# Attention scores computed in both orientations instead of turning the probabilities

## The edit

The scores are computed twice. First as before, queries on the partitions: VectorE adds the mask and takes the extremes, ScalarE makes exponentials only for their sums and puts them over the scores. Then `tr` turns the extremes of all 8 heads of a batch, `rows_hi` and `rows_lo` split them in two parts, and the DMA `mx` puts these below the queries' stack as rows 96 and 97, against rows of -1 in the keys' stack. `st` multiplies keys by queries over 98 rows and gives the scores turned, with the extreme taken off; `tmask` adds the turned mask and `expT` writes the turned exponentials to SBUF. `turn`, `turn2` and `pT` are gone. The inverses are turned as 8 rows (`tri`), copied (`rows`) and spread over the partitions by eight DMAs (`inv`) in place of `inverse_wide`, `spread` and `sc`. The stacks are filled by chunk, each part by one DMA of 128 partitions (columns of Wq and Wk are permuted on the host for it), in two halves with semaphores of their own. Keys and queries are projected one after the other into the first score bank, values into it after the last head's mask. The last pair uses stacks too; its first batch, not its second, works beside in the gated buffers. The order lists of all engines are new.

```diff
-        q_stack, k_stack = sb("q_stack", [STACK, HEADS_PER_CHUNK, C, N], f32r), sb(
-            "k_stack", [STACK, HEADS_PER_CHUNK, C, N], f32r)
+        q_stack, k_stack = (sb(name, [STACK + TOPS, C, HEADS_PER_CHUNK, N], f32r)
+                            for name in ("q_stack", "k_stack"))
...
+            def flip_bank_of(self, h):
+                return self.flip_bank if h % 2 == 0 else self.score_bank[1]
...
-            def stack(dst, source, order, part, stacked):
+            def stack(stacks, source, c, order, part, stacked):
                 for p in [p for p, of in enumerate(order) if of == part]:
-                    for r in range(HEADS_PER_CHUNK):
-                        rows = slice(r * HEAD_DIM, (r + 1) * HEAD_DIM)
-                        sp.dma_start(dst[p * HEAD_DIM:(p + 1) * HEAD_DIM, r, :, :].bitcast(f32),
-                                     source[part == "lo"][rows, :, :].bitcast(f32)).then_inc(stacked, 16)
+                    sp.dma_start(stacks[c][p * HEAD_DIM:(p + 1) * HEAD_DIM].bitcast(f32),
+                                 source[part == "lo"][:, c, :].bitcast(f32)).then_inc(stacked[c], 16)
...
+                    if name == "mx":
+                        sp.wait_ge(L.top_lo_made, at(1, 0))
+                        for rows, m, heads in L.q_tops:
+                            sp.dma_start(rows.bitcast(f32), L.top[m][heads, :].bitcast(f32)).then_inc(L.tops_stacked, 16)
...
-                if name == "turn" and h > 0:
-                    wait_ge(pe, L.probsT_made, at(HEADS, h - 1))
-                if name in ("turn", "turn2"):
-                    n = 0 if name == "turn" else 1
-                    wait_ge(pe, L.probs_made, at(HEADS * C, h * C + n))
-                    for m in range(C):
-                        last = nc.tensor.matmul(
-                            L.turn_bank[:, m * N + n * P:m * N + (n + 1) * P],
-                            L.probs[:, h % 2, n, m * P:(m + 1) * P], ident[:],
-                            is_transpose=True, start=True, stop=True)
+                if name == "tr":
+                    wait_ge(pe, L.masked, at(HEADS * C, HEADS * C - 1))
+                    wait_ge(pe, L.flip_masked, at(HEADS, -2))
+                    for n in range(C):
+                        last = nc.tensor.matmul(L.flip_bank[0:HEADS, n * P:(n + 1) * P],
+                                                L.stat[b][:, n, 0, :], ident[:],
+                                                is_transpose=True, start=True, stop=True)
+                    last.then_inc(L.tops_turned, 1)
+                if name == "st":
+                    if h == 0:
+                        pe.wait_ge(L.minus_set, 16 * (HEADS_PER_CHUNK if L is main else C))
+                        pe.wait_ge(L.tops_stacked, batch * (16 * len(L.q_tops)))
+                    if h == 1:
+                        wait_ge(pe, L.masked, at(HEADS * C, HEADS * C - 1))
+                    if h >= 2:
+                        wait_ge(pe, L.flip_masked, at(HEADS, h - 2))
+                    queries, keys = L.query(h), L.key(h)
+                    for n in range(C):
+                        last = nc.tensor.matmul(L.flip_bank_of(h)[:, n * N:(n + 1) * N],
+                                                keys[:, n * P:(n + 1) * P], queries,
+                                                start=True, stop=True)
+                    last.then_inc(L.flipped, 1)
...
-                if name == "pT":
-                    act.wait_ge(L.probs_turned, head)
+                if name == "expT":
+                    act.wait_ge(L.flip_masked, head)
                     wait_ge(act, L.mixed, at(GROUPS, h // HEADS_PER_CHUNK - GROUPS))
-                    copy(flat(L.probsT[h]), L.turn_bank[:], L.probsT_made)
+                    nc.scalar.activation(flat(L.probsT[h]), L.neg_flipped[:, h % 2].rearrange("p c n -> p (c n)"),
+                                         ACT.Exp, scale=-1.0).then_inc(L.probsT_made, 1)
...
+                if name == "tmask":
+                    dve.wait_ge(L.flipped, head)
+                    wait_ge(dve, L.probsT_made, at(HEADS, h - 2))
+                    nc.vector.tensor_tensor(L.neg_flipped[:, h % 2].rearrange("p c n -> p (c n)"),
+                                            L.flip_bank_of(h)[:], flat(maskT), ALU.add).then_inc(L.flip_masked, 1)
```

More of the change, by code:

```diff
@@ L40 @@
 TENSOR_ORDER = in_order("""
[L41 to L50, removed]
@@ new lines @@
+    rh_hi:01 z_tanh:00 expT:15+2 expT:16+2 z_tanh:01 expT:17+2 cand:00 cand:01 hT_hi:00 exp:00+1
+    hT_hi:01 h_hi:00 h_hi:01 exp2:00+1 exp:01+1 exp2:01+1 oT_hi:10+2 exp:02+1 exp2:02+1 a_hi:10 a_hi:11
+    exp:03+1 exp2:03+1 exp:04+1 exp2:04+1 exp:05+1 r_tanh:10 exp2:05+1 exp:06+1 r_tanh:11 exp2:06+1
+    exp:07+1 rows_hi:00+1 rh_hi:10 exp2:07+1 z_tanh:10 rh_hi:11 z_tanh:11 rows:00+1 x1T_hi:10+1 cand:10
+    expT:00+1 cand:11 hT_hi:10 k_hi:10+1 hT_hi:11 expT:01+1 expT:02+1 h_hi:10 h_hi:11 q_hi:10+1
@@ L89 @@
[L89 to L93, removed]
@@ L272, in build @@
         side = Lane("_side")
-        side.score_bank, side.turn_bank, side.mix_bank = gate_bank[0:2], gate_bank[2], gate_bank[3]
-        side.x1T, side.qT = (half(aT_hi, 0), half(aT_lo, 0)), (half(aT_hi, 1), half(aT_lo, 1))
-        side.kT, side.oT_parts = (half(rhT_hi, 0), half(rhT_lo, 0)), (half(rhT_hi, 1), half(rhT_lo, 1))
-        side.v_sb, side.inverse_wide = half(kept, 0), half(kept, 1)
-        side.spread_sb, side.oT = half(move, 0), half(move, 1)
-        side.neg_scores, side.probs = four(r_tanh), four(z_tanh)
+        side.score_bank, side.flip_bank, side.mix_bank = gate_bank[0:2], gate_bank[2], gate_bank[3]
+        side.x1T, side.qT = (half(h_hi, 0), half(h_lo, 0)), (half(h_hi, 1), half(h_lo, 1))
+        side.kT, side.oT_parts = (half(hT_hi, 0), half(hT_lo, 0)), (half(hT_hi, 1), half(hT_lo, 1))
+        side.q_stack = [one_chunk(t) for t in (aT_hi, aT_lo)]
+        side.k_stack = [one_chunk(t) for t in (rhT_hi, rhT_lo)]
+        side.q_tops = [(t[STACK + m:STACK + m + 1], m, slice(c * HEADS_PER_CHUNK, (c + 1) * HEADS_PER_CHUNK))
+                       for m in range(TOPS) for c, t in enumerate(side.q_stack)]
+        side.v_sb, side.spread_sb, side.oT = half(kept, 0), half(move, 0), half(move, 1)
+        side.neg_scores, side.neg_flipped = four(r_tanh), four(z_tanh)
+        side.stat = [sb("stat_side", [P, C, 2, HEADS])]
+        side.top = tuple(t[0:HEADS, 0, :] for t in side.oT_parts)
+        side.inverse_rows = half(kept, 1)[0:HEADS, 0, :]
         side.probsT = [half(t, n) for t in (hT, rhT, x_in, xT_in) for n in range(2)]
@@ L324, in first, with last_pair @@
             return isinstance(i, int) and i == 0
-        def stacked(j):
-            return not (isinstance(j, int) and j == PAIRS - 1)
+        def last_pair(j):
+            return isinstance(j, int) and j == PAIRS - 1
         def pairs_of(k):
@@ L428, in body @@
+                        wait_ge(sp, L.flipped, at(HEADS, (c + 1) * HEADS_PER_CHUNK - HEADS - 1))
+                        stack(L.q_stack, L.qT, c, Q_PARTS, "lo", L.q_stacked)
                     if name == "k_sh":
                         sp.wait_ge(L.k_hi_made, at(1, 0))
-                        stack(k_stack, L.kT, K_PARTS, "hi", k_stacked)
+                        stand_alone(sp)
+                        wait_ge(sp, L.flipped, at(HEADS, (c + 1) * HEADS_PER_CHUNK - HEADS - 1))
+                        if L is side:
+                            sp.dma_start(side.k_stack[c][STACK:STACK + TOPS].bitcast(f32),
+                                         k_stack[STACK:STACK + TOPS, c].bitcast(f32)).then_inc(side.minus_set, 16)
@@ new lines, in body @@
+                    if name == "inv":
+                        sp.wait_ge(L.inverse_rows_made, at(1, 0))
+                        stand_alone(sp)
+                        wait_ge(sp, L.oT_made, at(1, -1))
+                        for h in range(HEADS):
+                            of, g = divmod(h, HEADS_PER_CHUNK)
+                            sp.dma_start(L.spread_sb[g * HEAD_DIM:(g + 1) * HEAD_DIM, of, :],
+                                         L.inverse_rows[h:h + 1, :].unsqueeze(1).to_broadcast([1, HEAD_DIM, N]),
+                                         ).then_inc(L.inverse_spread, 16)
@@ L546, in attention @@
                     pe.wait_ge(x1_made, nth(j, 1, 0))
-                    wait_ge(pe, L.masked, at(HEADS * C, -C * b - 1))
+                    wait_ge(pe, L.v_made, at(1, -1))
                     for c in range(C):
@@ L556, in attention @@
                 if name == "q":
-                    pe.wait_ge(L.x1T_hi_made, batch)
-                    pe.wait_ge(L.x1T_lo_made, batch)
-                    wait_ge(pe, L.masked, at(HEADS * C, -1))
+                    pe.wait_ge(L.k_lo_made, batch)
                     for c in range(C):
-                        last = product(L.score_bank[1][:, c * N:(c + 1) * N], w_s["wq"],
-                                       (L.x1T[0], L.x1T[1]), columns(c), whole)
```

(97 more changed lines are left out.)

219 lines of the change are left out of this document (134 added, 85 removed).

## What the kernel has to compute

```python
h = x                                       # 32 x 256 x 256, float32
for _ in range(3):
    a = adj @ h                             # in_mat and out_mat are both adj
    av = concat([a, a])
    z = sigmoid(av @ w3.T + h @ u3.T + ...)
    r = sigmoid(av @ w4.T + h @ u3.T + ...)
    hv = tanh(av @ w5.T + (r * h) @ u5.T + ...)
    h = (1 - z) * h + z * hv
x1 = layernorm(x + h)
q, k, v = (x1 @ W + b split in 8 heads of 32 for W, b in (Wq, bq), (Wk, bk), (Wv, bv))
scores = q @ k.T / sqrt(32) + (1 - adj) * -1e9        # 256 x 256 for each head
out = softmax(scores) @ v
y = layernorm(x1 + out @ Wo + bo)
```

## The kernel as it stood

| what | before |
|---|---|
| median of 3 runs | 1369.39 us (1364.12 to 1369.94) |
| the profiled execution | 1362.71 us, span 1360.9 us |
| TensorE busy | 1329.7 us, 98% |
| VectorE busy | 909.5 us, 67% |
| ScalarE busy | 898.4 us, 66% |
| GpSimd busy | 410.7 us, 30% |
| mean granted TensorE clock | 0.996 |

### One profiled run, no edit

The page is one execution under the profiler, slowest core; times in us unless marked ns, Lnnn a source line. Parts: engine busy times, 40 slices in busy tenths (PEclk is TensorE's granted clock), DMA queues, the critical chain, the costliest instruction groups (busy, mean ns, idle before and its releaser), DMA issues.

```text
span 1360.9 us, 28318 instructions
## 1 busy us (share of the span) xinstructions
PE 1329.7 (98%) x8832; PEld 1128.7 (83%) x8832; DVE 909.5 (67%) x2485; ACT 898.4 (66%) x2183; POOL 410.7 (30%) x390
## 2 busy tenths in 40 slices
PE   7989999999999999999999999999999999999987
PEld 5778888888888888888888888888888888888876
DVE  5455767666686666677666686666767667676677
ACT  4537767576776756777577675767767577675766
POOL 2322342234232332333224322332333223422311
PEclk9999999999999999999999999999999999999989
DMA  5021122321213222132321213212132221223200
GB/s 177 2 70 48 24 72 55 86 55 33 68 39 85 54 48 67 29 79 54 85 52 25 71 44 85 54 40 67 31 85 54 72 54 29 71 53 85 54 8 25
DMA packets 65986, 77.82 MB, mean 57 GB/s; under 512 B 13472, under 2 KB 42912, under 8 KB 65952
## 3 DMA queue, kind: packets, MB, share of 16 engines
q1 hardware_dynamic: 65952, 77.39, 22.2%
HBM read 21.77 MB, written 8.39 MB: 22 GB/s over the span
## 4 chain that ended last, share of the span: by engine, by line
PE 91%; DVE 1%; ACT 1%; issue 1%; POOLq 0%; POOL 0%; DVEq 0%; ACTq 0%
PE gate_bank L463 56%; PE turn_bank L616 8%; PE score_bank L463 6%; PE mix_bank L632 5%; PE score_bank L598 4%; PE turn_bank L463 3%; PE gate_bank L533 3%; PE mix_bank L463 3%; PE score_bank L551 1%; PE turn_bank L646 1%; ACT stage L761 0%; ACT z_tanh L761 0%; ACT probsT L677 0%; DVE stage L962 0%; DVE hT L883 0%
## 5 line engine op out<-in xcount | busy, mean ns | idle before, releaser
L1046 POOL TENSOR_TENSOR rhT_lo<-rhT,rhT_hi 128x512 fp32r<-128x512 f32 x96 | 122.8, 1293 | 689.6 <-ACT rhT_hi L677 689.4
L761 ACT ACTIVATE stage<-stage,neg_max 128x256 f32<-128x256 f32 x496 | 246.4, 500 | 68.3 <-DVE neg_max L962 68.3
L962 DVE CUSTOM_DVE_ANT_0 stage<-score_bank,mask 128x256 f32<-128x256 f32 x496 | 188.8, 421 | 83.5 <-PE score_bank L598 52.7
L463 PE MATMUL gate_bank<-aT_hi,w_hi 128*128 128x512 f32 x576 | 233.1, 405 | 0.7 <-ACT aT_hi L677 0.7
L463 PE MATMUL gate_bank<-aT_hi,w_lo 128*128 128x512 f32 x576 | 227.6, 395 | 0.0
L463 PE MATMUL gate_bank<-aT_lo,w_hi 128*128 128x512 f32 x576 | 178.5, 395 | 0.0
L677 ACT ACTIVATE probsT<-turn_bank 128x512 f32<-128x512 f32 x248 | 147.4, 594 | 29.4 <-PE turn_bank L616 23.4
L616 PE MATMUL turn_bank<-ident,stage 128*128 128x128 f32 x992 | 156.6, 275 | 4.2 <-ACT probsT L677 4.2
L616 PEld LDWEIGHTS turn_bank<-ident,stage 128*128 128x128 f32 x992 | 118.1, 141 | 27.9 <-issue 9.1
L876 DVE SCALAR_TENSOR_TENSOR move<-z_tanh,gate_bank 128x512 f32<-128x512 f32 x96 | 65.9, 686 | 105.1 <-ACT gate_bank L725 105.1
L463 PEld LDWEIGHTS gate_bank<-aT_lo,w_hi 128*128 128x128 f32 x576 | 107.1, 188 | 25.0 <-DVE aT_lo L793 0.3
(11 more groups left out here) (194 smaller groups left out, 3212.2 us busy)
## 6 DMA issues: line engine op xcount, KB each, us to landing
k_stack<-kT_hi SPq DMA_DIRECT2D x240, 64.0 KB, 2.0
q_stack<-qT_hi SPq DMA_DIRECT2D x240, 64.0 KB, 2.0
xT_in<-xT SPq DMA_DIRECT2D x34, 256.0 KB, 3.2
x_in<-x SPq DMA_DIRECT2D x34, 256.0 KB, 3.8
out<-y SPq DMA_DIRECT2D x32, 256.0 KB, 2.2
k_stack<-kT_lo SPq DMA_DIRECT2D x120, 64.0 KB, 2.0
q_stack<-qT_lo SPq DMA_DIRECT2D x120, 64.0 KB, 2.0
stage<-w4T SPq DMA_DIRECT2D x1, 512.0 KB, 7.0
```

The source lines that it names most:

```text
L463: last = nc.tensor.matmul(psum, left_at(left[l], c), right_at(right[r], c), start=(start and n == 0), stop=(stop and n == wanted[-1]), ski ...
L761: nc.scalar.activation(L.probs[:, h % 2, n, :], L.neg_scores[:, h % 2, n, :], ACT.Exp, scale=-1.0, bias=neg_max[b][:, h, n:n + 1], accum_o ...
L962: nc.vector.tensor_tensor_reduce(out=L.neg_scores[:, h % 2, n, :], in0=L.score_bank[h % 2][:, n * N:(n + 1) * N], in1=mask[:, n, :], scale ...
L1046: nc.gpsimd.tensor_tensor(rhT_lo[:, c, :], rhT[:, c, :], rhT_hi[:, c, :].bitcast(f32), ALU.subtract).then_inc(rh_lo_made, 1)
```

## Timing with the edit

Faster: a run takes 1.4% less time than it did.

The kernel went from 1366.91 us (median of 4 runs, 1364.12 to 1369.94) to 1348.43 us (median of 4, 1347.24 to 1349.29): ratio 0.9864, 95% interval 0.9835 to 0.9892. The gain of 1.4% is clear of the spread of the runs, but it is less than the 2% from which a kernel is called faster here, so of the three outcomes it is the one called the same. The profiled execution took 1348.22 us, with a span of 1346.3 us.

The account below looks back on a forecast made before the run. The prediction took TensorE, busy for 98% of the span, to bound the kernel. 1369 us less 50 for cheaper heads, plus 5 of waits and 10 at the end, gave 1334 us, with a range of 1308 to 1365 us.

Parts of the forecast that it names:

- save 0.20 us a head: In each head's turning: two matmuls replacing four transposes save 0.13 to 0.20 us, 31 to 50 us over 248 heads.
- new waits in the steady pairs: In the steady pairs: 5 us allowed for waits at the new step between the two sets of scores.
- the step between the two sets of scores: Maxima turned, split and moved by DMA; claimed to lie behind other products in steady pairs, with 5 us of waits allowed.
- the end behind the last pair's layer norm: In the last pair, where nothing hides the new step: 10 us longer, from masked additions and transfers.
- VectorE's masked additions: In the last pair: 16 additional masked additions, less the 8 copies VectorE does there now, cost 5 us.
- the transfers behind stacks, maxima and inverses: In the last pair: these transfers, with nothing to hide them, cost another 5 us or so.
- The forecast's way to the other side: VectorE, at 80%, holds TensorE 3 us or more in each of 16 pairs: about 1385 us; chance of slower 0.12.

## Afterwards

### Why the prediction was right in direction and 14 us too low

The forecast was a gain of 35 us; the kernel gained 18.5 us between the medians, about half of it. The time lies in the forecast's range, but the gain stays under 2%, the outcome called the same, to which the forecast gave a chance of 0.10 against 0.78 for faster.

The main cause of the measured gain is TensorE's work. The forecast said that TensorE bounds the kernel, and that two matmuls of 0.24 us in place of four transposes of 0.44 us save 0.20 us a head. This held: TensorE's busy time per pair of batches fell by 3.2 us, which is 16 heads of 0.20 us, and with the four transposes put back as additional work TensorE's work grew by 6.35 us a pair (0.40 us a head), the pair got 5.55 us longer and the kernel took 1433.62 us. Over the 15 pairs between the first layer norm and the last the gain in work is 48 us; the forecast had 50 over 248 heads, which is 48 over the 240 of these pairs.

Two terms were mis-sized. For new waits in the steady pairs the forecast allowed 5 us, since the step between the two sets of scores lies behind other products. That step did lie hidden; another did not. All DMAs go through SyncE's one queue, in order, and the eight that spread one batch's inverses stand straight ahead of the next batch's stacks, so that the first scores wait some 0.7 us a pair for their last part. TensorE's idle time grew from 0.2 to 1.1 us a pair, 14 us in all, of which moving those eight DMAs behind half of the stacks alone gave back 0.71 us a pair: 1337.84 us instead of 1348.43, with nothing left out. Another 0.3 us a pair is a new wait for VectorE's first layer norm; it stayed with the masked additions cut short, and its cause was not tried. The forecast priced the transfers for the end only, and never laid the queue's order beside the order of the products.

For the end behind the last pair's layer norm the forecast allowed 10 us, 5 for VectorE's masked additions and 5 for the transfers behind stacks, maxima and inverses; it got 18.2 us longer (54.0 to 72.2). The transfers are the term that was too small. In the chain of waits of this end SyncE's issues and the landing of what they moved hold 31 of the 72.2 us; the two longest pieces are the landings of the last stack and of the last inverses:

```profile
1297.90 6.87 DMA aT_lo<-h_lo
1330.67 4.93 DMA stage<-inverse_rows
```

For the masked additions no cost is shown: with the turned mask cut to 16 of 512 columns alone the end stayed at 73.0 us. With the last stacks not filled alone it fell to 66.5 us, no further, since TensorE then stood for 3.77 us for VectorE's work on the batch before; with the short mask, the unfilled stacks and no spreading of the last pair's inverses it fell to 60.1 us. The windows of the end show where the time went. After the change, from the last variance to the first score of the last pair, from there to the last product with the values, and to the end:

```profile
1274.10:1296.60 22.50, 15.39 (x100) 13.25 (x100) 17.61 (x46) 12.40 (x30) 1.73 (x2) 0.86 0.51 87
1296.60:1333.60 37.00, 31.65 (x206) 22.75 (x206) 28.32 (x97) 28.44 (x87) 3.24 (x3) 0.67 0.69 63
1333.60:1346.30 12.70, 4.22 (x28) 3.71 (x24) 7.08 (x19) 0.95 (x2) 1.50 (x2) 0.67 0.23 66
```

And the same three stretches before:

```profile
1306.90:1322.90 16.00, 13.62 (x97) 11.50 (x97) 8.95 (x26) 7.87 (x19) 1.01 (x1) 0.79 0.05 17
1322.90:1350.40 27.50, 27.36 (x257) 21.70 (x256) 23.43 (x92) 22.51 (x77) 3.22 (x3) 1.00 0.02 6
1350.40:1360.90 10.50, 3.36 (x24) 2.95 (x24) 7.02 (x19) 0.70 (x2) 1.50 (x2) 0.78 0.18 65
```

The stretches grew by 6.5, 9.5 and 2.2 us. In the first TensorE now waits 4.91 us for the stacks, which the last pair did without before. In the second VectorE and ScalarE have 5 to 6 us more work each, DMA is busy for 0.69 instead of 0.02 of the stretch, and the granted clock, which goes between two levels, 2.4 and 1.2 GHz, is 0.67 on average instead of 1.00: it fell while TensorE stood for those 4.91 us (0.69 on average from 1291.7 to 1296.6 us, 0.50 behind them), and at the lower level the sixteen matmuls of a product with the values take 1.87 us where they take 1.00 at the higher one. The same 330 instructions of the end kept TensorE busy for 51.3 us at a mean granted clock of 0.73, and for 42.6 us at 0.88 with the end freed as above. What the clock alone costs in time was not tried.

The forecast's way to the other side, that a VectorE at 80% holds TensorE in every pair, did not happen: VectorE was at 78%, and with most of its added work taken away a pair took 79.65 instead of 79.84 us.

Altogether: 34.2 us gained in the pairs (48 of work less 14 of waits), 18.2 us lost in the end and 1.4 us in the start, which is the 14.6 us by which the profiled span fell.

### What to carry to other kernels

When work leaves the engine that bounds a kernel, price it from start to start in the timeline, gaps included; that price held to about a tenth. Then lay the new transfers into the order of the one queue that issues them, beside the order in which the bounding engine wants their results: a transfer whose result is wanted late must not stand ahead of one whose result is wanted next. And price the last iteration by itself: issues and landings that the other iterations hide stand there one behind the other, and when one limit is taken away another may stand right behind it, so a single removal shows only part of what a limit costs.

### What the runs showed of the hardware

An issue on SyncE's queue took 0.55 to 0.64 us where it was not held up, for 32 KB as for 128 KB between parts of SBUF, so the 24 issues for the last pair's stacks, and one more among them, stood in line from 1283.1 to 1299.7 us. The Trainium skill ("DMA: Bandwidth & Descriptors", section "Issuing engines are not separate DMA queues") calls the time to initiate a DMA usually small relative to the DMA itself; here one issue is small beside the 4.4 us in which a transfer of 32 KB landed, but eight in a row took 5.42 us. Issues right behind such spreading took longer: two took 2.22 us behind eight DMAs of one row each and 5.04 us behind two of four rows, against 1.20 us otherwise.

Spreading four rows over 128 partitions by one DMA of 128 KB was slower, not faster, than four DMAs that spread one row over 32. Near the end of the kernel, for one batch from the first issue to the last landing, two of the large ones took 12.7 us (1376.10 to 1388.84, with the last stack still in flight at first), and in the kernel with the end freed eight small ones took 10.1 us (1296.82 to 1306.94). While only spreading DMAs were being issued, the mean busy share of the 16 DMA engines was 0.21 with the large ones (1395.5 to 1399.0 us) and 0.83 with the small ones (723.5 to 726.0 us). The Trainium skill ("DMA: Bandwidth & Descriptors", section "Rules for kernel authors") says that the outermost dimension of the access patterns sets how many DMA engines a transfer uses, at most as many as its size when that is under 16. By that rule four heads outermost would use four engines, and one head with its 32 repeats is not held to so few; the trace agrees, by those busy shares.

Two waits of TensorE are followed by a lower granted clock. Behind the one of 4.91 us at the end of the changed kernel it was 0.50, the lower level, from 1296.6 to 1314.0 us, and sixteen matmuls of a product with the values took 1.87 us. Behind one of 4.08 us in a steady pair, with two spreading DMAs, it was 0.71 on average from 778.2 to 784.0 us and 1.00 again after that, and the sixteen took 1.44 us. Behind a wait of 1.04 us in the changed kernel's pairs they took 1.00 us, at a granted clock of 1.00.
